# A fused attention-map and mixture-of-experts block: slots of hidden chunks dealt anew, the two output sums added at other times

### Which function is being tuned?

```python
# x: 4 batches x 256 tokens x 256 features
x = x + tanh(g_xattn) * attention_map(ctx, layernorm(x))     # top-76 mask per row of a 256x256 similarity
y = layernorm(x)
combine = top2_softmax(y @ gate_w.T)                         # 8 experts, 2 kept per token
h = silu(y @ w_gate[e]) * (y @ w_up[e])                      # 8 experts x 176 hidden = 1408 = 11 chunks of 128
moe = sum_e combine[:, e] * (h @ w_down[e])
sh = silu(y @ sw_gate) * (y @ sw_up)                         # 704 hidden = 5 chunks of 128 and a tail of 64
x = x + tanh(g_ffn) * (moe + sigmoid(y @ shared_gate_w) * (sh @ sw_down))
```

### What was edited?

The slots are dealt anew: chunks (0,1), (2,3), (4, tail), (5,6), ..., (13,14), (15). Slot 2 holds the last shared chunk and the tail, so that all shared work lies in slots 0 to 2 and slots 3 to 8 are expert chunks alone. The weight pieces are packed in the matching order. The tail's product is made in place in PSUM, and the comb transpose moves from slot 1 to slot 2. `add_shared` comes first now, in slot 8 of the same batch (slot 6 in the last one); `add_experts` follows in slot 3 of the next batch. In the last batch the expert sum has one bank for each 128 rows (`down0` and `sim_ps`), the last slot's matmuls go row tile by row tile, and each row tile is added and stored by itself. The top-k rounds of slots 3 and 4 stand behind the slot's products instead of ahead of them.

```diff
-C_SLOT = SH_CH // 2
-C_SLOTS = PAIRS - C_SLOT
+C_SLOT = SH_CH // 2 + 1
+C_SLOTS = SLOTS - C_SLOT
...
+def chunks_of(m):
+
+    if m < SH_CH // 2:
+        return 2 * m, 2 * m + 1
+    if m < C_SLOT:
+        return SH_CH - 1, CHUNKS
+    return tuple(c for c in (2 * m - 1, 2 * m) if c < CHUNKS)
...
+        def expert_rows(g, r):
+
+            if g < NB - 1:
+                return down_ps[0][:, r * D:(r + 1) * D]
+            return (down_ps[0], sim_ps)[r][:, 0:D]
...
@@ gate_up
                 if s >= 2:
                     pe.wait_ge(silu_done, s - 1)
                     pe.wait_ge(t2_done, s - 1)
+                    if (s - 2) % SLOTS == C_SLOT - 1:
+                        pe.wait_ge(tail_lo_done, g + 1)
...
@@ down
                 if m == 0 and g >= 1:
+                    pe.wait_ge(shared_added, 2 * g)
+                if m == C_SLOT and g >= 1:
                     pe.wait_ge(out_done, 2 * g)
-                if m == C_SLOT and g >= 1:
-                    pe.wait_ge(moe_added, g)
...
+                if s == NSLOT - 1:
+                    high_times_both(0, 0)
                     low_made(pe, s)
+                    low_times_high(0, 0).then_inc(first_rows_done, 1)
+                    high_times_both(0, 1)
+                    low_times_high(0, 1).then_inc(down_done, 1)
                     return
...
-                gate_up(s, between={0: lambda: logits(g), 1: lambda: transpose_comb(g)}.get(m))
+                gate_up(s, between={0: lambda: logits(g), 2: lambda: transpose_comb(g)}.get(m))
...
@@ vector
+            def add_shared(b):
+                dve.wait_ge(shared_done, b + 1)
+                dve.wait_ge(down_done, SLOTS * b + C_SLOT)
+                for r in range(2):
+                    xr = xs[:, 2 * b + r, :]
+                    dve.scalar_tensor_tensor(xr, shared_rows(r), shared_w[:, b, r:r + 1], xr,
+                                             ALU.mult, ALU.add).then_inc(shared_added, 1)
+
+            def add_experts(b):
+
+                dve.wait_ge(shared_added, 2 * (b + 1))
+                if b < NB - 1:
+                    xb = xs[:, 2 * b:2 * b + 2, :]
+                    dve.wait_ge(down_done, SLOTS * (b + 1))
+                    dve.scalar_tensor_tensor(xb, down_ps[0][:, :].rearrange("p (r n) -> p r n", r=2), c_ffn, xb,
+                                             ALU.mult, ALU.add).then_inc(out_done, 2)
                     return
...
                 for r in range(2):
                     xr = xs[:, 2 * b + r, :]
+                    dve.wait_ge(*((first_rows_done, 1) if r == 0 else (down_done, NSLOT)))
+                    dve.scalar_tensor_tensor(xr, expert_rows(b, r), c_ffn, xr, ALU.mult, ALU.add).then_inc(out_done, 1)
...
-                if 2 < m < 5 and b < NB:
-                    topk_rounds(b, *TOPK_DONE[m:m + 2])
...
                 hidden(s)
-                if m == 0 and g >= 1:
-                    add_moe(g - 1)
-                if m == 1 and g >= 1:
-                    add_shared(g - 1)
-                if m <= 2 and b < NB:
-                    topk_rounds(b, *TOPK_DONE[m:m + 2])
+                if m == 3 and g >= 1:
+                    add_experts(g - 1)
+                if m == (8 if b < NB else 6):
+                    add_shared(g)
+                if m < 5 and b < NB:
+                    first, end = TOPK_DONE[m:m + 2]
+                    topk_rounds(b, first, end - (m == 2))
+                    if m == 2:
+                        tail_lo(g)
+                        topk_rounds(b, end - 1, end)
+                elif m == 2:
+                    tail_lo(g)
...
-            tail_lo(NB - 1)
-            add_moe(NB - 1)
-            add_shared(NB - 1)
+            add_experts(NB - 1)
```

More of the change, by code:

```diff
@@ L41 @@
 TAIL = E * EI + SI - CHUNKS * P
-PAIRS = CHUNKS // 2
-SLOTS = PAIRS + 1
+SLOTS = CHUNKS // 2 + 1
 TOPK = int(NTOK * 0.3)
@@ L49 @@
 TOPK_DONE = [1, 2, 4, 6, 8, ROUNDS]
-C_SLOT = SH_CH // 2
-C_SLOTS = PAIRS - C_SLOT
+C_SLOT = SH_CH // 2 + 1
+C_SLOTS = SLOTS - C_SLOT
 BIG = 3.0e38
-assert 2 * PAIRS == CHUNKS and TAIL == 64 and NTOK == 2 * P
+assert SH_CH == 5 and CHUNKS == 16 and TAIL == 64 and NTOK == 2 * P
 PIECE = 1024
[L58 to L61, removed]
+PIECES = [("gu", (0, 1)), ("gu", (2, 3)), ("wd", (0, 1, 2, 3)), ("gu", (4, CHUNKS)),
+          ("gu", (5, 6)), ("gu", (7, 8)), ("wd", (4, 5, 6, 7)), ("gu", (9, 10)), ("gu", (11, 12)),
+          ("wd", (8, 9, 10, 11)), ("gu", (13, 14)), ("wd", (12, 13, 14, 15)), ("gu", (15,))]
 C_IOTA, C_HALF, C_SCAL, C_GW = P, P + 8, P + 9, P + 12
@@ L71, with place, columns @@
 WARM_LOAD, WARM_COPY, WARM_TOPK, WARM_Y = 7, 3, 7, 12
+def place(kind, chunk):
+    for n, (what, chunks) in enumerate(PIECES):
+        if what == kind and chunk in chunks:
+            return n, n * PIECE + chunks.index(chunk) * (512 if kind == "gu" else 256)
 def gu_at(chunk):
-    n = PIECES.index(("tail", CHUNKS) if chunk == CHUNKS else ("gu", chunk - chunk % 2))
-    return n, n * PIECE + (0 if chunk == CHUNKS else 512 * (chunk % 2))
+    return place("gu", chunk)
 def wd_at(chunk):
[L82 to L87, removed]
+    if chunk == CHUNKS:
+        n, col = gu_at(CHUNKS)
+        return n, col + 256
+    return place("wd", chunk)
+def chunks_of(m):
[4 more added lines that the diff above has]
+    return tuple(c for c in (2 * m - 1, 2 * m) if c < CHUNKS)
+def columns(m):
+    return NTOK * len(chunks_of(m))
 def build(nc, x, qk_in, const, wpack, out):
@@ L186, in build @@
             "stat2_step", "mv2_done", "y_done", "ylo_done", "route_step", "dz_done", "comb_done"))
-        t2_done, hid_done, moe_added, out_done, k_copied, shared_done = (sem(n) for n in (
-            "t2_done", "hid_done", "moe_added", "out_done", "k_copied", "shared_done"))
+        t2_done, hid_done, shared_added, out_done, k_copied, shared_done = (sem(n) for n in (
+            "t2_done", "hid_done", "shared_added", "out_done", "k_copied", "shared_done"))
+        first_rows_done = sem("first_rows_done")
         lg_copied, tail_lo_done = sem("lg_copied"), sem("tail_lo_done")
@@ L226, in qk_bank, with shared_rows @@
             return (up_ps[1], gate_ps[0], gate_ps[1], up_ps[0])[b]
-        def shared_cols(m):
-            return min(max(SH_CH - 2 * m, 0), 2) * NTOK
         def low_made(eng, s):
-            if s % SLOTS == PAIRS:
+            eng.wait_ge(hlo_done, s + 1)
+            if s % SLOTS == C_SLOT - 1:
                 eng.wait_ge(tail_lo_done, s // SLOTS + 1)
-            else:
-                eng.wait_ge(hlo_done, s // SLOTS * PAIRS + s % SLOTS + 1)
+        def expert_rows(g, r):
+            if g < NB - 1:
+                return down_ps[0][:, r * D:(r + 1) * D]
+            return (down_ps[0], sim_ps)[r][:, 0:D]
+        def shared_rows(r):
+            return down_ps[1][:, r * D:(r + 1) * D]
         block = ctx.enter_context(nc.Block())
@@ L333, in gate_up @@
                     pe.wait_ge(t2_done, s - 1)
-                chunks = (2 * m, 2 * m + 1) if m < PAIRS else (CHUNKS,)
-                for q, c in enumerate(chunks):
+                    if (s - 2) % SLOTS == C_SLOT - 1:
+                        pe.wait_ge(tail_lo_done, g + 1)
+                for q, c in enumerate(chunks_of(m)):
                     n, col = gu_at(c)
@@ L339, in gate_up @@
                         pe.wait_ge(wlo_done, n + 1)
-                    banks = (gate_ps, up_ps) if m < PAIRS else (gate_ps,)
+                    banks = (gate_ps, up_ps) if c < CHUNKS else (gate_ps,)
                     for y_part, made, parts in ((yT_hi, yhi_done, (w_hi, w_lo)), (yT_lo, ylo_done, (w_hi,))):
@@ L359, in down @@
                 if m == 0 and g >= 1:
+                    pe.wait_ge(shared_added, 2 * g)
+                if m == C_SLOT and g >= 1:
                     pe.wait_ge(out_done, 2 * g)
-                if m == C_SLOT and g >= 1:
-                    pe.wait_ge(moe_added, g)
-                chunks = (2 * m, 2 * m + 1)
+                chunks = chunks_of(m)
                 if g == 0:
-                    piece = wd_at(chunks[-1] if m < PAIRS else CHUNKS)[0]
-                    pe.wait_ge(whi_done, piece + 1)
-                    pe.wait_ge(wlo_done, piece + 1)
@@ L368, in down @@
-                if m == PAIRS:
-                    col = wd_at(CHUNKS)[1]
-                    low_made(pe, s)
[L372 to L376, removed]
-                    return
@@ L379, in down @@
[L379 to L390, removed]
+                    for c in chunks:
+                        pe.wait_ge(whi_done, wd_at(c)[0] + 1)
+                        pe.wait_ge(wlo_done, wd_at(c)[0] + 1)
@@ new lines, in rows_of_sum, with rows, high_times_both @@
+                def rows_of_sum(r):
+                    return expert_rows(g, r) if m >= C_SLOT else shared_rows(r)
+                def rows(q, r):
+                    return slice(q * NTOK + r * P, q * NTOK + (r + 1) * P)
+                def high_times_both(q, r):
+                    at = wd_at(chunks[q])[1]
```

(110 more changed lines are left out.)

### What did one profiled run look like?

How to read it: one execution, slowest core, us unless ns; L and a number is a source line. 1 busy time by engine, 2 the same in 40 slices (tenths; PEclk the granted TensorE clock), 3 DMA queues, 4 the chain that set the end, 5 groups by cost and what they waited for, 6 DMA issues and landing times.

```text
span 178.1 us, 3579 instructions
## 1 busy us (share of the span) xinstructions
PE 165.8 (93%) x1316; PEld 154.5 (87%) x1317; DVE 132.6 (74%) x436; ACT 72.6 (41%) x133; POOL 83.7 (47%) x88
## 2 busy tenths in 40 slices
PE   7959478999999999999999999999999999999992
PEld 2434138999999999998999999998999999999991
DVE  0699987899977998999779997999487733333343
ACT  3499603854445353321342633302544143222240
POOL 2599829799399422540434214602543023333320
PEclk9995799999999999999999999999999999999998
DMA  4999742540000000400000003100000013000001
GB/s 141 297 404 305 230 123 70 169 88 4 0 0 4 6 0 0 90 3 0 4 0 2 4 0 48 40 4 0 0 4 2 0 20 72 2 4 0 0 0 59
DMA packets 4881, 9.77 MB, mean 55 GB/s; under 512 B 480, under 2 KB 3120, under 8 KB 4864
## 3 DMA queue, kind: packets, MB, share of 16 engines
q1 hardware_dynamic: 4816, 9.47, 18.1%
q0 software_dynamic: 48, 0.08, 0.1%
HBM read 7.98 MB, written 1.05 MB: 51 GB/s over the span
## 4 chain that ended last, share of the span: by engine, by line
PE 70%; DVE 25%; issue 2%; ACT 1%; POOL 1%; DVEq 0%; POOLq 0%
PE gate L348 22%; PE down L386 21%; PE up L348 19%; DVE work L594 9%; DVE top L590 8%; PE gate L395 2%; DVE xs L731 1%; DVE h L708 1%; DVE h L699 1%; PE misc L302 1%; PE misc L318 1%; PE misc L316 1%; PE misc L294 1%; ACT silu_sb L501 1%; PE up L277 1%
## 5 line engine op out<-in xcount | busy, mean ns | idle before, releaser
L810 POOL TENSOR_TENSOR h_lo<-h,h_hi 128x512 fp32r<-128x512 f32 x32 | 41.4, 1294 | 77.3 <-ACT h_hi L512 77.3
L512 ACT ACTIVATE h_hi<-h 128x512 fp32r<-128x512 f32 (+1 forms) x36 | 21.9, 608 | 48.4 <-DVE h L708 39.7
L348 PE MATMUL gate<-yT_hi,w_hi 128*128 128x256 f32 x136 | 36.0, 288 | 1.2 <-DVE h L708 0.6
L348 PE MATMUL gate<-yT_hi,w_lo 128*128 128x256 f32 x136 | 34.5, 278 | 0.0
L699 DVE TENSOR_TENSOR h<-gate,c_sb 128x512 f32<-128x512 f32 (+1 forms) x24 | 15.4, 642 | 22.9 <-ACT gate L499 20.9
L348 PE MATMUL up<-yT_hi,w_hi 128*128 128x256 f32 x128 | 32.3, 277 | 0.0
L348 PE MATMUL up<-yT_hi,w_lo 128*128 128x256 f32 x128 | 32.3, 277 | 0.0
L386 PE MATMUL down<-w_hi,h_hi 128*128 128x256 f32 x128 | 31.9, 283 | 0.0
L386 PE MATMUL down<-w_lo,h_hi 128*128 128x256 f32 x128 | 31.7, 281 | 0.0
L805 POOL TENSOR_TENSOR w_lo<-raw,w_hi 128x1024 fp32r<-128x1024 f32 (+1 forms) x13 | 29.8, 2301 | 1.0 <-DVE y L628 0.9
L348 PEld LDWEIGHTS gate<-yT_hi,w_hi 128*128 128x128 f32 x136 | 25.6, 188 | 2.1 <-issue 2.0
(11 more groups left out here) (126 smaller groups left out, 249.7 us busy)
## 6 DMA issues: line engine op xcount, KB each, us to landing
raw<-wpack SPq DMA_DIRECT2D x12, 512.0 KB, 4.4
xs<-x SPq DMA_DIRECT2D x4, 256.0 KB, 6.9
out<-xs SPq DMA_DIRECT2D x8, 128.0 KB, 2.1
c_sb<-cT SPq DMA_DIRECT2D x4, 128.0 KB
raw<-wpack SPq DMA_DIRECT2D x1, 256.0 KB, 2.6
qk_sb<-qk_in SPq DMA_DIRECT2D x1, 192.0 KB, 5.5
qk_sb<-qk_in SPq DMA_DIRECT2D x1, 96.0 KB, 2.5
const_sb<-const POOLq DMA_DIRECT2D x1, 80.0 KB, 3.6
```

What stands on the lines that cost most here:

```text
L348: last = pe.matmul(dst[s % 2][:, q * NTOK:(q + 1) * NTOK], w[:, wk], y_part[:, g, k * NTOK:(k + 1) * NTOK], start=(y_part is yT_hi and k = ...
L512: act.activation(h_hi[rows, s % 3, 0:cols], h32[rows, s % 2, 0:cols], ACT.Copy).then_inc(hhi_done, 1)
L810: pool.tensor_tensor(h_lo[:, s % 3, :], h32[:, s % 2, :], h_hi[:, s % 3, :].bitcast(F32), ALU.subtract).then_inc(hlo_done, 1)
```

### What were the times without the change?

| What | Value |
|---|---|
| time, median of 3 runs (lowest to highest) | 179.52 us (179.48 to 181.35) |
| the profiled execution: its own time, and its span | 179.87 us, 178.1 us |
| PE busy | 165.8 us, 93% of the span, 1316 matmuls |
| DVE busy | 132.6 us, 74% |
| ACT, POOL busy | 72.6 us (41%), 83.7 us (47%) |
| chain that ended last: PE, DVE | 70%, 25% of the span |
| first gate matmul of batch 0 | starts at 27.28 us |
| DVE product of 256 columns (gate times c, line 699), mean of 4 | 421 ns |
| POOL subtraction for h_lo, 512 columns (line 810), mean of 32 | 1294 ns |
| store of 128 KB, issue to landing, median of 8 | 2.1 us |

### What happened to the run time?

The kernel now needs 1.2% less time.

The kernel after takes 177.58 us (median of 6 runs, 177.30 to 178.66), the one before 179.50 us (median of 6, 179.11 to 181.35). By the medians the kernel after is 1.92 us faster. The ratio is given as 0.9879 with a 95% interval of 0.9848 to 0.9909, or 1.2% faster.

A forecast was written before the change was run, and what follows sets the result against it. PE's own work was taken to set the time from first to last gate matmul. Waits in the middle (0.7 us) and the end (0.75 us) gave about 1.4 us off 179.52: 178.1 us, 8 times in 10 between 177.2 and 179.3.

The forecast's parts named there:

- within 1%: Whole kernel's time: the outcome class given chance 0.68, against 0.24 for faster and 0.08 for slower by over 1%.
- The waits of PE in the middle: Between first and last matmul: PE's waits for DVE's products (0.6 us) and comb (0.2 us) would mostly go, 0.7 us.
- PE's work would be left alone: From first gate matmul to last: same chunks and same 298 gate, up and down matmuls a batch, in other slots.
- DVE would get no more work in slots 0 to 4: Slots 0 to 4: no added DVE work, since the shared add moves to slot 8.
- At the end one add of a row tile would be left behind the last matmul: After the last matmul: one add of about 0.44 us left, ending near 175.09, 0.75 us earlier; last store follows in 2.1 us.
- The last slot's chain: Last slot: silu, products, copy and half of POOL's work, about 2.4 us, covered by 24 down matmuls, 2.85 us; no PE wait.
- The way to the other side: Slot 8's DVE work delays next top-k and routing 1.4 us; PE waits, about 180.5 us; slower by over 1%: 0.08.

### Why was the prediction right, and where its sizes were off?

**The main cause of the measured 1.92 us is the order of DVE's work.** In the kernel before, the products of slot 3 stood behind four top-k rounds in a row, and PE stalled at slot 5's first gate matmul in each of batches 0 to 2. With the top-k rounds of slots 3 and 4 put behind the products and nothing else changed, the kernel before took 178.15 us, and the stretch from the first gate matmul to the last matmul shrank from 147.34 to 145.78 us. The two profiled spans lie 2.3 us apart, 0.4 more than the medians. Of these 2.3 us, 1.56 are this, about 0.3 the wait for comb (1.83 - 1.56), and 0.6 the end; the first gate matmul came 0.11 us later. The other way round, with the top-k rounds put back ahead of the products in the kernel after, the stretch grew from 145.51 to 148.87 us.

**Forecast and measurement.** The prediction was 178.1 us, about 1.4 us faster than before, within a range of 177.2 to 179.3 us. The measured 177.58 us lies in it. The likeliest outcome had been called "within 1%" (0.68, against 0.24 for faster by more), and it became 1.2% faster, since the middle brought more than forecast. That the time came within 0.5 us is in part luck: the middle alone brought 1.1 us more than forecast, and 0.15 us less at the end, 0.11 us of a later first gate matmul and the 0.4 us between spans and medians took over half of that away.

**The waits of PE in the middle would go, 0.7 us.** The mechanism held, the size did not: the middle brought 1.83 us. This is the term that was mis-sized, for two reasons. First, the price was read from the list of waits, as 0.6 and 0.2 us. A listed wait counts from the end of the last matmul's record, and the records overlap. Start to start, the stall listed at 0.32 us cost 0.56 us. Second, the stall of batch 0 was missed, because the profile puts it down to "issue" (0.16 us) and not to DVE. It ended 0.10 us after DVE's product (the other two 0.15 us after theirs), and it went when only the order of DVE's work was changed. The three stalls cost 0.39, 0.56 and 0.55 us, and the comb wait 0.35 us; that sum, 1.85 us, is what the middle gave (1.83 us). The Trainium skill's page "TensorE: Matmul & The Clock Gate", sections "Single matmul latency" and "Back-to-back issue gap", bears on the overlap: by the page's warm formulas, given for a single bf16 matmul, one of 256 columns lasts (398 + 256) / 2.4 = 272 ns and starts 256 / 2.4 + 2.5 = 109 ns after the one before, which are estimates. The second section adds that its formula is for an isolated matmul and comes out too short for small ones in a stream with weight loads. The traces, of float32 matmuls in such a stream, have 276 to 282 ns for most (with modelled ends) and 113 to 118 ns at a granted clock of 1.00, the 2.4 GHz level. So the trace agrees nearly, and the measured distance is the longer one.

**PE's work would be left alone, and DVE would get no more work in slots 0 to 4.** Both held, but the new slots as such gave nothing to the middle. With the old slots, the top-k rounds behind the products and the comb transpose 1.4 us later, the stretch took 145.38 us, as short as the 145.51 us of the full change. With the new slots and the old order of the top-k rounds it took 148.87 us, worse than before: in batch 0 PE had 158 instead of 166 matmuls between the first gate matmul and slot 5, and no wait for comb, so it was ready for slot 5 about 1.6 us earlier (at 45.29 against 46.91 us, 0.2 us of it from the earlier start), but DVE, with as many top-k rounds as ever, had slot 3's products only 0.5 us earlier (46.59 against 47.13). What the new slots allow is the early shared add and the end.

**At the end one add of a row tile would be left behind the last matmul, and all would end 0.75 us earlier.** The direction held, the size was 0.60 us. The last add ended 0.62 us after the last matmul, not 0.47. The forecast had the first row tile's add through by then, and it was not: DVE began it at 172.65, so the second one began only at 173.05, although the last matmul was over at 172.90. With the old end put back on the kernel after, the last add ended 1.70 us after the last matmul and the kernel took 178.66 us, 1.1 us more. There the expert add came wholly after the last matmul, where the kernel before had the first 0.44 us of it under the tail's matmuls.

**The last slot's chain (silu, two products, copy, subtraction) would fit under the 24 down matmuls, about 2.4 us against 2.85.** It held: the chain took 2.55 us (169.39 to 171.94), the low part was ready 0.32 us ahead of its matmul, and PE shows no wait there.

**The way to the other side (DVE pushed back by 1.4 us through the shared add in slot 8, 180.5 us)** did not come. On the way into batch 2 DVE ended the shared add at 100.1 us and had the routing done at 104.0 us. That is 3.3 us after the batch's first gate matmul, where it was 2.9 us before: DVE was pushed back by 0.4 us. Slot 3's products of that batch ended 2.30 us ahead of need. The order decided, not the load: only when the top-k rounds stood ahead of the products again did the kernel take 180.52 us.

**Left open.** The two parts of the end, the early shared add and the split by row tile, were not taken apart on the chip. Of the 1.08 us that the old end costs on the new slots, by the durations in the traces (an estimate) the first is worth the 0.88 us of the two shared adds, and the second about 0.2 us (one add of 0.75 us begun 0.1 us after the last matmul, against the 0.62 us measured).

### What carries over to other kernels?

Where PE is the bottleneck and its matmuls overlap, price a stall start to start against the steady pace, not by the listed idle time: here it was 0.56 us for 0.32 listed, and one listed as "issue" was a wait for DVE. On an engine that serves the bottleneck and does filler work as well, put the filler behind the product that is waited for. That one move, in a kernel where PE went on 0.10 to 0.15 us after the late products, gave 1.56 of the 1.83 us for which a deal of slots, banks and weights had been made anew. After the last matmul every add counts in full, so move the sums that are ready ahead of it.

### What did the runs show of the hardware that was not expected?

The stretch from 10 to 20 us of the kernel after, when the transfers of weights and x are under way, and the long one behind it (columns: length, PE busy and count, granted clock, share of the DMA engines, GB/s):

```profile
10.00:20.00 10.00, 9.74 (x23) 0.50 0.90 315
...
40.00:170.00 130.00, 130.00 (x1126) 1.00 0.06 12
```

In some executions the mean clock reads 0.999 or 1.00, and these are not shorter but longer. Measured beside the experiments, the kernel before had four such, with spans of 179.4 to 179.5 us, and fifteen others of 177.4 to 178.6 us. The kernel with the old end had three, of 177.9 to 178.1 us, against 175.8 to 177.1 us for the other seven. The kernel after with the top-k rounds put back had one, of 180.3 us, against 178.0 to 179.4 us for the other nine. Of the kernel after one of six was so, 176.9 against 175.5 to 175.9 us. None of these executions has a trace here, so where their extra microsecond or so lies was not seen.
